# Rows between two wide products: normalised in place and turned by TensorE instead of DMA transposes

## What was changed

`yb` and the DMA transposes between Wo and W are gone. VectorE normalises all four pieces of a row block and writes them over that row block's part of `ctx`, untransposed; TensorE then turns the 32 squares of 128 x 128 into four PSUM banks, and ScalarE copies them back over the same place. The order of all engines is now one list, `seq`: the turn of a row block stands two jobs behind its last Wo job, and the last two row blocks are turned behind the first two jobs of W. The latent product is split in two groups (3 + 2 row blocks and 2 + 2 on even cores, 4 + 3 on odd ones), and its first group stands ahead of the W jobs. Banks are no longer taken in turn but by which comes free first. The latent weights are loaded once, at the first Wo block, and stay. Between the passes the first 1024 columns of a finished row are stored first, and the residual for the next pass is loaded over them before all rows are stored.

```diff
+
+        self.seq = []
+        for q, tiles in enumerate(passes):
+            groups = self.lora_groups(q)
+            held = []
+            for n, (jq, ph, b, i) in enumerate(self.jobs):
+                if jq != q:
+                    continue
+                k = tiles.index(i)
+                if ph == 1 and b == 0:
+                    if k == 0:
+                        self.seq.append(("lora", q, 0))
+                    if k == 3:
+                        self.seq.append(("lora", q, 1))
+                    self.seq.append(("main", n, 0))
+                    held.append(n)
+                    for z in [z for z in held if self.jobs[z][3] in groups[0] or k >= 3]:
+                        self.seq.append(("close", z, 0))
+                        held.remove(z)
+                    if k < 2:
+                        self.seq.append(("turn", q, tiles[len(tiles) - 2 + k]))
+                else:
+                    self.seq.append(("main", n, 0))
+                    self.seq.append(("close", n, 0))
+                    if ph == 0 and b == NB - 1 and k >= 2:
+                        self.seq.append(("turn", q, tiles[k - 2]))
+            assert not held
+
+        self.bank_of = {}
+        self.freed_by = {}
+        closed = {n: z for z, (kind, n, _) in enumerate(self.seq) if kind == "close"}
+        order = [(z - 8, bk, None) for z, bk in enumerate(ACC_BANKS)]
+        for z, (kind, n, i) in enumerate(self.seq):
+            uses = {"main": [("main", n)], "lora": [("lora", n, i)], "close": [],
+                    "turn": [("turn", n, i, j) for j in range(4)]}[kind]
+            for u in uses:
+                order.sort(key=lambda o: o[0])
+                free, bk, before = order.pop(0)
+                assert free < z or kind == "turn", (free, z)
+                self.bank_of[u], self.freed_by[u] = bk, before
+                order.append((closed[n] if kind == "main" else z, bk, u))
 
     def nk(self, d):
...
@@ -160,7 +199,8 @@
 
     def lora_groups(self, q):
         tiles = self.passes[q]
-        return [tiles[k:k + 4] for k in range(0, len(tiles), 4)]
+        cut = min(4, len(tiles) - 2)
+        return [tiles[:cut], tiles[cut:]]
 
     def y_piece(self, q, i, j):
...
-                            for c in range(4):
-                                y = last - 4 + c
-                                g.wait_ge(S["ytr%d" % (y % NY)], 16 * (y // NY + 1))
-                                g.dma_start(out=m.lat(q, c).rearrange("p (k w) -> p k w", k=8),
-                                            in_=d_lat[c]).then_inc(S["lat%d" % c], 16)
+                        if k == 1:
+                            g.wait_ge(S["t_pv"], r.steps)
+                            g.dma_start(out=m.eye, in_=d_mask[:, 128:256]).then_inc(S["eye"], 16)
+                            g.dma_start(out=m.lat.rearrange("p (c w) -> p c w", c=4),
+                                        in_=d_lat.rearrange("c p k w -> p c (k w)")).then_inc(S["lat"], 16)
 
 
...
+                before = r.freed_by[use]
+                if before is None:
+                    bk = r.bank_of[use]
+                    if bk < 4:
+                        t.wait_ge(S["v_s"], r.piece0[r.steps])
+                    elif bk < 6:
+                        t.wait_ge(S["a_q"], len(r.q_tasks))
+                    elif bk == 6:
+                        t.wait_ge(S["a_ctx"], r.steps)
+                elif before[0] == "main":
+                    t.wait_ge(S["v_r"], before[1] + 1)
+                elif before[0] == "turn":
+                    t.wait_ge(S["a_y"], r.y_piece(*before[1:]) + 1)
+                else:
+                    t.wait_ge(S["v_h"], 2 * before[1] + before[2] + 1)
+
...
-                        t.wait_ge(S["v_s"], r.piece0[r.steps])
-                    elif a == 7:
-                        t.wait_ge(S["a_ctx"], r.steps)
-                    elif a == 6:
-                        pass
-                    elif r.accs[a - 8][0] == "job":
-                        t.wait_ge(S["v_r"], r.accs[a - 8][1] + 1)
-                    else:
-                        t.wait_ge(S["v_h"], sum(len(r.lora_groups(e)) for e in range(r.accs[a - 8][1] + 1)))
+                    bank_free(("main", n))
                     if ph == 1 and b == 0:
-                        for j in range(4):
-                            y = r.y_piece(q, i, j)
-                            t.wait_ge(S["ytr%d" % (y % NY)], 16 * (y // NY + 1))
+                        t.wait_ge(S["a_y"], r.y_piece(q, i, 3) + 1)
                 first = i == r.passes[q][0]
...
-                t.matmul(acc_ps(r.acc_at["job", n]), m.hb[:, i * 128:(i + 1) * 128], m.lora[k % 2],
+                if b == 0:
+                    t.wait_ge(S["v_h"], 2 * q + (1 if i in r.lora_groups(q)[1] else 0) + 1)
+                t.matmul(acc_ps(r, n), m.hb[:, i * 128:(i + 1) * 128], m.lora[k % 2],
                          start=False, stop=True).then_inc(S["t_g"], 1)
 
-            def job(n):
-                for _ in wide_products(n, 0, DC):
-                    pass
-                if r.jobs[n][1]:
-                    lora_product(n)
+            def turn(q, i):
+                for j in range(4):
+                    y = r.y_piece(q, i, j)
+                    out = bank(r.bank_of["turn", q, i, j]).bitcast(BF16)
+                    if y == 0:
+                        t.wait_ge(S["eye"], 16)
+                    t.wait_ge(S["v_y"], y + 1)
+                    bank_free(("turn", q, i, j))
+                    for k in range(8):
+                        mm = t.transpose(out[:, k * 128:(k + 1) * 128], m.ctx[:, 8 * j + k, i * 128:(i + 1) * 128], m.eye)
+                    mm.then_inc(S["t_y"], 1)
+
+            def lora_latent(q, e):
+                group = r.lora_groups(q)[e]
+                out = bank(r.bank_of["lora", q, e])[:, 0:128 * len(group)]
+                bank_free(("lora", q, e))
+                if q == 0 and e == 0:
+                    t.wait_ge(S["lat"], 16)
+                t.wait_ge(S["a_y"], r.y_piece(q, group[-1], 3) + 1)
+                for kc in range(DC):
+                    mm = t.matmul(out, m.lat[:, kc * 128:(kc + 1) * 128],
+                                  m.ctx[:, kc, group[0] * 128:(group[-1] + 1) * 128],
+                                  start=(kc == 0), stop=(kc == DC - 1))
+                mm.then_inc(S["t_h"], 1)
 
...
@@ -605,29 +649,22 @@
             ctx_out(r.steps - 1)
 
             ln = 0
-            for q, tiles in enumerate(r.passes):
-                for i in tiles:
+            for kind, n, i in r.seq:
+                if kind == "turn":
+                    for j in range(4):
+                        sc.wait_ge(S["t_y"], r.y_piece(n, i, j) + 1)
+                        sc.copy(m.y(i, j), bank(r.bank_of["turn", n, i, j]).bitcast(BF16)
+                                .rearrange("p (k c) -> p k c", k=8)).then_inc(S["a_y"], 1)
+                if kind == "close" and r.jobs[n][2] == NB - 1:
+                    q, ph, b, i = r.jobs[n]
                     e = r.row_of(q, i)
                     ln += 1
                     sc.wait_ge(S["v_mv"], ln)
                     sc.activation(sd[:, e:e + 1], mv[:, e, 1:2], AF.Sqrt, bias=eps, scale=1.0).then_inc(S["a_sd"], 1)
-                    sc.wait_ge(S["v_nm"], ln)
-                    for j in (2, 3):
-                        y = r.y_piece(q, i, j)
-                        if y >= NY:
-                            sc.wait_ge(S["ytr%d" % (y % NY)], 16 * (y // NY))
-                        if q:
-                            sc.wait_ge(S["t_h"], sum(len(r.lora_groups(z)) for z in range(q)))
-                        sc.activation(m.yb[y % NY], m.row[e][:, j * 1024:(j + 1) * 1024], AF.Identity,
-                                      bias=nmr[:, e:e + 1], scale=rstd[:, e:e + 1]).then_inc(S["a_y"], 1)
-                for i in tiles:
-                    e = r.row_of(q, i)
-                    ln += 1
-                    sc.wait_ge(S["v_mv"], ln)
-                    sc.activation(sd[:, e:e + 1], mv[:, e, 1:2], AF.Sqrt, bias=eps, scale=1.0).then_inc(S["a_sd"], 1)
-                    sc.wait_ge(S["v_nm"], ln)
-                    sc.activation(m.row[e][:, 2560:4096], m.row[e][:, 2560:4096], AF.Identity,
-                                  bias=nmr[:, e:e + 1], scale=rstd[:, e:e + 1]).then_inc(S["a_o"], 1)
+                    if ph:
+                        sc.wait_ge(S["v_nm"], ln)
+                        sc.activation(m.row[e][:, 2560:4096], m.row[e][:, 2560:4096], AF.Identity,
+                                      bias=nmr[:, e:e + 1], scale=rstd[:, e:e + 1]).then_inc(S["a_o"], 1)
 
 
...
@@ -729,44 +766,29 @@
                 v.scalar_tensor_tensor(nmr[:, e:e + 1], mv[:, e, 0:1], -1.0, rstd[:, e:e + 1],
                                        ALU.mult, ALU.mult).then_inc(S["v_nm"], 1)
                 if ph == 0:
-                    for j in (0, 1):
-                        y = r.y_piece(q, i, j)
-                        if y >= NY:
```

(160 more changed lines are left out.)

## The computation

```python
# x: (4, 2048, 4096); 32 heads of 128 in 8 groups; every product has 4096 rows or columns
ctx = softmax(causal(q @ k.T) / sqrt(128)) @ v
x = layernorm(x + ctx @ Wo + bo)                 # the rows between Wo and W
h = einsum('bsd,nrd->nbsr', x, lora_A)           # 8 x 16 = 128 latent columns
x = layernorm(x @ W.T + bias + einsum('nbsr,nor->bso', h, lora_B * coef))
```

## Where the time went without the edit

| | us |
|---|---|
| median of three runs | 2243.79 |
| lowest, highest | 2238.6, 2250.36 |
| the profiled execution's own time | 2240.66 |
| span of its slowest core (core 6) | 2239.1 |
| spans of all cores | 2211.2 to 2239.1 |
| core 6: TensorE busy (share of the span) | 2016.0 (90%) |
| core 6: VectorE busy | 786.0 (35%) |
| core 6: ScalarE busy | 409.4 (18%) |

### Its profile

The page is one execution under the profiler, slowest core; times in us unless marked ns, Lnnn a source line. Parts: engine busy times, 40 slices in busy tenths (PEclk is TensorE's granted clock), DMA queues, the critical chain, the costliest instruction groups (busy, mean ns, idle before and its releaser), DMA issues.

```text
span 2239.1 us, 42897 instructions; the slowest of 8 cores (2211.2 to 2239.1 us)
## 1 busy us (share of the span) xinstructions
PE 2016.0 (90%) x16448; PEld 1596.2 (71%) x16448; DVE 786.0 (35%) x2022; ACT 409.4 (18%) x903; POOL 244.2 (11%) x456
## 2 busy tenths in 40 slices
PE   3999999999999988895999993999997899679996
PEld 2898965565665555553888882788886788558885
DVE  0000015555555444554332331433342333223333
ACT  0000014444554444443000011000001000010001
POOL 1000100000010000000111110111111111111110
PEclk8999999999999999997999997999998999889998
DMA  9999939887898688757888789576779999988896
GB/s 158 149 151 168 170 40 123 112 124 108 115 118 116 100 103 104 106 85 137 201 164 177 143 143 133 102 133 120 136 138 296 202 198 181 159 125 159 162 161 191
DMA packets 316992, 319.64 MB, mean 143 GB/s; under 512 B 240880, under 2 KB 245104, under 8 KB 310768
## 3 DMA queue, kind: packets, MB, share of 16 engines
q0 software_dynamic: 67520, 214.00, 58.5%
q1 hardware_dynamic: 249264, 102.81, 25.0%
HBM read 455.21 MB, written 18.87 MB: 212 GB/s over the span
## 4 chain that ended last, share of the span: by engine, by line
PE 76%; DMA 14%; SPq 4%; issue 2%; DVE 2%; ACT 1%; POOL 0%; DVEq 0%; POOLq 0%; ACTq 0%
PE P L491 41%; PE P L416 17%; DMA arena<-arena 8%; PE P L375 5%; PE P L378 5%; SPq L828 4%; PE P L441 3%; PE P L456 3%; DMA arena<-xs 2%; DMA arena<-xo 2%; DMA out<-arena 1%; DMA arena<-wo 1%; PE P L504 1%; ACT arena L586 1%; PE P L554 1%
## 5 line engine op out<-in xcount | busy, mean ns | idle before, releaser
L491 PE MATMUL P<-arena 128*128 128x256 bf16 x9216 | 1049.9, 276 | 93.3 <-DMA arena<-arena 68.4
L491 PEld LDWEIGHTS P<-arena 128*128 128x128 bf16 x9216 | 911.8, 99 | 215.6 <-issue 98.5
L416 PE MATMUL P<-arena 128*128 128x384 bf16 x3072 | 551.9, 327 | 0.8 <-DVE arena L641 0.8
L416 PEld LDWEIGHTS P<-arena 128*128 128x128 bf16 x3072 | 288.9, 98 | 181.4 <-issue 4.9
L713 DVE TENSOR_TENSOR arena<-P,arena 128x256 f32<-128x256 f32 x288 | 121.9, 424 | 568.3 <-PE P L491 291.2
L586 ACT ACTIVATE arena<-arena 128x128 bf16<-128x128 f32 (+8 forms) x288 | 238.5, 828 | 349.6 <-DVE arena L654 200.9
L654 DVE TENSOR_SCALAR_CACHE_REDUCE arena<-P 128x128 f32<-128x128 f32 (+7 forms) x256 | 194.0, 758 | 294.6 <-PE P L444 255.8
L375 PE MATMUL P<-arena 128*128 128x256 bf16 (+1 forms) x1280 | 138.3, 271 | 33.7 <-DMA arena<-xs 33.7
L456 PE MATMUL P<-arena 128*128 128x256 bf16 x720 | 105.7, 279 | 61.1 <-DMA arena<-arena 59.6
L375 PEld LDWEIGHTS P<-arena 128*128 128x128 bf16 x1280 | 118.3, 101 | 50.2 <-issue 34.7
L441 PE MATMUL P<-arena 128*128 128x512 bf16 (+3 forms) x480 | 132.3, 331 | 15.0 <-ACT arena L576 14.2
(11 more groups left out here) (43 smaller groups left out, 676.6 us busy)
## 6 DMA issues: line engine op xcount, KB each, us to landing
arena<-wo POOLq DMA_DIRECT2D x128, 512.0 KB, 10.0
arena<-wt POOLq DMA_DIRECT2D x128, 512.0 KB, 9.1
arena<-wq POOLq DMA_DIRECT2D x128, 256.0 KB, 5.2
arena<-xs POOLq DMA_DIRECT2D x15, 2048.0 KB, 24.4
arena<-xo SPq DMA_DIRECT2D x72, 256.0 KB, 6.8
out<-arena SPq DMA_DIRECT2D x9, 1280.0 KB, 6.5
out<-arena SPq DMA_DIRECT2D x9, 768.0 KB, 8.5
arena<-arena SPq DMA_TRANSPOSE x324, 4.3
```

What stands on the lines that cost most here:

```text
L416: mm = t.matmul(out, m.wq[h % NWQ][:, kc * 128:(kc + 1) * 128], m.x_own[:, first:first + cnt, kc, :], start=(kc == 0), stop=(kc == DC - 1))
L491: mm = t.matmul(out, m.ctx[:, kc, i * 128:(i + 1) * 128], m.ring[k % 2][:, kc * FW:(kc + 1) * FW], start=(kc == 0), stop=(kc == DC - 1 and ...
```

## Forecast, written ahead of the run

TensorE was taken to bound the kernel. Core 3's 2228.2 us, less 37.6 of waits, plus 13 for turns and 5 for copies, gave 2209; with 4.7 from span to median about 2213, predicted as 2212 us, range 2194 to 2231.

## On the chip

The edit saved 1.2% of the run time.

The changed kernel takes 2222.8 us (median) against 2246.0 us beside it: ratio 0.9878 (0.9849 to 0.9907). In a later series it took 2215.2 us, ratio 0.9852 (0.9818 to 0.9887). In some executions one die ran at a lower granted clock, which the medians count and the ratios don't; without these the changed kernel took 2218.0 and later 2215.0 us, and the kernel with the turns but not the new stores 2199.9 instead of 2205.4 us.

What follows compares the result with a forecast made beforehand.

Steps and rivals of the forecast that it cites:

- The main cause: Step from Wo to W: TensorE's wait for DMA transposes is removed, 68.4 us on core 6, 37.6 us on core 3.
- The cap: Gain is capped by the seven-block cores, which pass the step once; one of them ends last at about 2209 us.
- The price of a turn: 32 turns on TensorE cost about 1.9 us per row block: 17 us on core 6, 13 us on core 3.
- The sum: Core 3: 2228.2 - 37.6 + 13 + 5 = 2209 us; core 6: 2239.1 - 68.4 + 17 + 10 = 2198 us.
- The waits for the copies: ScalarE's copies hide except after each latent group's last block: 5 us in all on core 3, 10 us on core 6.
- The change of passes: Storing first columns first saves 10 us of VectorE's 49.8 us wait for residual rows, taking core 6 to 2188 us.
- The time: Seven-block core's end at about 2209 us, plus 4.7 us from profiled span to median: about 2213 us; predicted 2212 us.

## Looking back

### Why the prediction was right, and where it missed

- **The main cause, right.** It was foreseen that TensorE's wait for DMA transposes between Wo and W would go. It did: 68.4 us on core 6 (nine row blocks) and 37.6 us on core 3 (seven) before, none after, and for the stretch from the last attention product to the last wide product a nine-block core takes 1104.7 instead of 1150.6 us and a seven-block core 825.9 instead of 850.3 us (means of four). With the turns alone, and the stores between the passes as before, the kernel took 2205.4 us, ratio 0.983; with the new stores alone 2240.5 us, ratio 0.998. The turns, with what comes with them (normalisation in place, split latent product, bank order), are the whole gain; the parts were not run one by one, but on both cores the wait that went is larger than what the stretch gained.
- **The cap, right.** It was foreseen that a seven-block core, which passes the step once, would end last. One did in every execution. With only the nine-block cores changed the kernel took 2226.2 us (ratio 0.993), with only the seven-block cores changed 2240.4 us (0.999). The nine-block cores' 46 us are worth what lies above the slowest seven-block core, and the seven-block cores' gain counts only after that.
- **The price of a turn, right, but not its net cost.** 1.9 us for the 32 squares of a row block was foreseen; it is 1.78 us from start to start, 56 ns a square, 12.5 us for seven blocks. With turns and copies left out, though, the seven-block cores' stretch shrank by only 6.7 us (826.2 to 819.5): VectorE, which now normalises all four pieces, needs 5.4 us for a row block, and TensorE without turns waits for it. The sum had no term for VectorE. The Trainium skill (VectorE: DVE Perf Modes, "Rules for kernel authors") advises TensorE for a 128 x 128 transpose where PSUM will do as destination; the trace agrees, with the step's wait of 37.6 us gone for 12.5 us of turns on core 3. The Trainium skill's table (same page, "The three transpose paths") gives 390 ns for one square on TensorE; here one instruction lasts 219 ns, and back to back a square costs 56 ns.
- **The waits for the copies, mis-sized.** 5 us were taken for core 3 and 10 for core 6; they are 2.4 and 17.3 us. On core 6 the first latent product of a pass waited 7.2 and 7.6 us. ScalarE works in one fixed order and had to take the square root of row block 2, for which it waited 5.1 us for VectorE, before it could copy row block 0, whose turn was done; all later copies stood behind. The first latent product also needs other turns: on a nine-block core its group (three row blocks of five, two of four) ends with the block turned directly ahead of it, on a seven-block core (four of seven) a job and one more turn stand between. Both are read from the trace and the program; no run has another order. The copies themselves took 1.02 us on average, not 1.24. Core 6 at the first step:

```profile
1358.21 0.29 ACT L663 ACTIVATE arena<-arena 128x1 f32<-128x1 f32 x1 [5.12 <-DVE arena L757]
1358.41 3.73 ACT L656 COPY arena<-P 128x1024 bf16<-128x1024 bf16 x4
...
1363.95 1.95 PE L558 MATMUL P<-arena 128*128 128x128 bf16 x32
1373.12 7.34 PE L569 MATMUL P<-arena 128*128 128x384 bf16 x32 [7.22 <-ACT arena L656]
```

- **The change of passes, wrong.** 10 us were taken from storing first columns first. It brought nothing: the nine-block stretch was 1150.1 us with the new stores alone, against 1150.6. On core 6 TensorE's waits for a free bank and for Wo were together 20.0 us before, 16.3 and 20.3 us in two profiles of the changed kernel and 18.0 us with the turns alone; VectorE's wait for residual rows went from 49.8 to 47.4 us. What was one wait of 38 us and two of 5 to 7 became two of 18.6 and 19.8 us and one of 7.5. From 1670 to 1740 us the DMA engines of core 6 were busy for 1.01 to 1.06 of their time before the change, so another order would have had no free time to use. That last reason is read from the profile and was not tried alone.
- **Not in the sum: the clock.** Core 3's stretch gained 28.8 us, while the wait gone, the turns and the new waits give 37.6 - 12.5 - 2.4 = 22.7. Where TensorE stood still, from 1755 to 1770 us, the granted clock was 0.50, the lower of its two levels (1.2 and 2.4 GHz). Jobs of 32 products behind a stand-still took 5.29 and 6.46 us, where one at clock 1.00 takes 3.66, and 96 products took 13.42 us instead of 10.6; in the changed kernel one job did, 5.32 us, and the clock's mean stays at 0.91 or more. From such rows the lower clock cost core 3 some 7 us before and 1.7 us after, which is most of what the sum lacks (an estimate); another 2.0 us is a wait of the latent part for VectorE that is gone. The Trainium skill (TensorE: Matmul & The Clock Gate, "Part 1: The HAM clock gate") says that an idle array falls to 1.2 GHz; the trace agrees. On core 6 the same sum gives 68.4 - 16.0 - 17.3 = 35.1 of the 52.9 us that its stretch gained.
- **The time.** 2212 us were forecast, 2222.8 and later 2215.2 measured. Core 3 alone was met (2209 forecast, 2207.7 measured), and by luck: 19.6 us were to go, its stretch lost 28.8 us, but its attention ended 10.5 us later (1360.0 to 1370.5), which the sum held fixed. Core 6 is alike: 41 us, or 51 with the stores, were to go, its stretch lost 52.9 us and its attention ended 16.0 us later, for 2202.0 us against 2198 or 2188. Against the stretch's 24 us, the mean span of the seven-block cores fell only by 10.4 us in the first series (2219.2, taken in a later series, to 2208.8) and 12.6 in the second (2213.8 to 2201.2); the rest went to an attention that ended later.

The idle time of the step, before and in the changed kernel, on core 3 (start and end, us; busy us of TensorE, its weight loads, VectorE, ScalarE, GpSimd; clock, DMA share, GB/s), and before also two jobs with the stand-still ahead of them:

```profile
1755.00:1770.00 15.00, 0.00 (x0) 0.00 (x0) 0.32 (x2) 1.43 (x2) 0.00 (x0) 0.50 1.33 88
1770.00:1790.00 20.00, 16.94 (x128) 13.49 (x128) 10.12 (x20) 7.98 (x9) 0.00 (x0) 0.85 1.14 191
...
1793.29 5.29 PE L491 MATMUL P<-arena 128*128 128x256 bf16 x32 [3.35 <-DMA arena<-arena]
1807.96 6.46 PE L491 MATMUL P<-arena 128*128 128x256 bf16 x32 [9.38 <-DMA arena<-arena]
```

```profile
1730.00:1750.00 20.00, 19.11 (x203) 17.28 (x200) 11.23 (x23) 2.35 (x5) 2.57 (x5) 1.00 0.88 121
1750.00:1770.00 20.00, 18.43 (x201) 16.21 (x202) 17.39 (x35) 15.25 (x19) 3.65 (x5) 0.91 0.18 27
```

### What to carry to other kernels

When cores have different shares of the work, write the sum for each kind of core: the change is worth what it takes from the slowest kind, down to the next kind's end, and that end scatters with stages the change doesn't touch. A transpose on TensorE is cheap where it fills time that TensorE would lose to a slower partner anyway: here 12.5 us of turns cost 6.7 on a seven-block core. An engine that gets a second duty does it in program order, so it is worth trying to put work whose input is ready ahead of work that waits; that was not tried here.

### What was not expected of the hardware

The attention of the seven-block cores is the same code in all kernels, yet it ends at other times. Against the kernel before in the same series (for the first one, the 17 executions of the next), the changed kernel's seven-block cores lost 14.0 and 11.5 us of their stretch's gain in mean span, in two series; with the turns but not the new stores they lost 1.5 us. So it seems to go by kernel, and not only by execution. The attention waits for its own DMA transposes. These waits up to 1050 us, when no core has yet reached anything that the change touches, are on core 1, before, changed (second time), and with the turns but not the new stores:

```profile
PE P L456 <- DMA arena<-arena: 36.2, 17, 7.4
```

```profile
PE P L493 <- DMA arena<-arena: 53.5, 17, 15.0
```

```profile
PE P L493 <- DMA arena<-arena: 41.1, 20, 7.2
```

Mean of the four seven-block cores: 41.4 us before, 49.9 and 50.8 in two profiles of the changed kernel, 41.4 with the turns alone, 37.8 without turns and copies. The median DMA transpose of these cores took 5.9 to 6.1 us from issue to landing in the changed kernel and 5.5 to 5.8 before, but 5.8 to 5.9 with the turns alone, where the waits were those of before. Since nothing changed had run by then, contention from the changed steps is excluded for this part; what remains (where the program or its data lie, or chance between few profiles) was not tried and stays open. It is worth 10 us or more of the time, as much as many changes.
